# One-hots for the graph tables: sixteen nodes per VectorE instruction in a ring of two, slots read in PSUM

**Profiler page.** How to read it: one execution, slowest core, us unless ns; L and a number is a source line. 1 busy time by engine, 2 the same in 40 slices (tenths; PEclk the granted TensorE clock), 3 DMA queues, 4 the chain that set the end, 5 groups by cost and what they waited for, 6 DMA issues and landing times. The chain is left out here.

```text
span 4074.1 us, 51535 instructions
## 1 busy us (share of the span) xinstructions
PE 3078.1 (76%) x15611; PEld 2539.8 (62%) x15612; DVE 2366.1 (58%) x4114; ACT 1022.8 (25%) x1960; POOL 2059.6 (51%) x1783
## 2 busy tenths in 40 slices
PE   4446666666666565856989769999979996999698
PEld 2235555555555444645888657777759885788586
DVE  8457777777777554437999751111146666333433
ACT  1111111111111021212555423333325552000222
POOL 4677777777777535444864088878600000011333
PEclk8768888888888877988999969999989998999899
DMA  3478888878888673442666484556524442445433
GB/s 102 144 198 230 231 230 230 229 229 230 230 229 230 195 274 111 71 91 80 222 161 161 196 139 12 9 7 13 7 65 135 143 135 80 184 165 175 124 64 51
DMA packets 317792, 591.68 MB, mean 145 GB/s; under 512 B 100508, under 2 KB 221600, under 8 KB 308736
## 3 DMA queue, kind: packets, MB, share of 16 engines
q0 software_dynamic: 160880, 301.94, 34.8%
q1 hardware_dynamic: 137552, 235.63, 18.3%
q10 hardware_dynamic: 19264, 52.97, 4.2%
HBM read 428.73 MB, written 164.27 MB: 146 GB/s over the span
## 5 line engine op out<-in xcount | busy, mean ns | idle before, releaser
L2121 POOL DMA_INDIRECT gnn_got<-kv,gnn_index x928 | 880.1, 948 | 283.0 <-issue 272.9
L2182 PE MATMUL gnn_p_out<-gnn_got,gnn_ident 128*128 128x264 f32 x1856 | 586.9, 484 | 0.0
L2182 PEld LDWEIGHTS gnn_p_out<-gnn_got,gnn_ident 128*128 128x128 f32 x1856 | 446.0, 247 | 97.9
L2162 PE MATMUL gnn_p_stage<-gnn_q,gnn_scaled 128*128 x236 | 102.1, 521 | 470.8 <-issue 470.8
L2233 DVE TENSOR_TENSOR gnn_prod<-gnn_got,gnn_p_stage 128x2048 f32<-128x2048 f32 x116 | 265.4, 2288 | 214.7 <-DMA gnn_got<-kv,gnn_index 214.7
L2162 PEld LDWEIGHTS gnn_p_stage<-gnn_q,gnn_scaled 128*128 128x128 f32 x236 | 40.2, 213 | 518.5 <-issue 518.5
L2532 POOL DMA_INDIRECT count_table<-cell_of,cell_at x192 | 312.8, 1629 | 97.3 <-issue 53.7
L2532 POOL DMA_INDIRECT weight_table<-cell_of,cell_at x192 | 316.9, 1651 | 76.7 <-issue 47.2
L2698 PE MATMUL tables_p_pair<-tables_spread,tables_hot 128*128 128x100 f32 x2816 | 336.9, 279 | 16.5 <-DVE tables_spread L2672 16.4
L2698 PEld LDWEIGHTS tables_p_pair<-tables_spread,tables_hot 128*128 128x128 f32 x2816 | 324.3, 194 | 28.7 <-DVE tables_spread L2672 28.7
L799 DVE SCALAR_TENSOR_TENSOR ffn_acc<-ffn_pC,ffn_gates,ffn_acc 128x256 f32<-128x256 f32 x200 | 88.9, 480 | 395.9 <-PE ffn_pC L643 395.9
(11 more groups left out here) (450 smaller groups left out, 5332.5 us busy)
## 6 DMA issues: line engine op xcount, KB each, us to landing
slabs<-weight_table SPq DMA_DIRECT2D x25, 1600.0 KB, 6.9
weight_table<-tables_weight_slab SPq DMA_DIRECT2D x11, 3200.0 KB, 11.3
count_table<-tables_count_row SPq DMA_DIRECT2D x11, 3200.0 KB, 15.9
gnn_cell<-count_table ACTq DMA_DIRECT2D x50, 576.0 KB, 3.8
state<-gnn_out SPq DMA_DIRECT2D x116, 136.0 KB, 3.4
ffn_xs<-by_expert SPq DMA_DIRECT2D x60, 260.0 KB, 3.4
gnn_got<-kv,gnn_index POOLq DMA_INDIRECT x928, 3.8
gnn_cell<-count_table ACTq DMA_DIRECT2D x25, 448.0 KB, 3.4
```

Of the source, the lines that this page charges most:

```text
L2121: pool.indirect_dma_start(out=got[k][:, r, :], out_offset=None, in_=kv_dram, in_offset=rows_at(index[k][:, r:r + 1])).then_inc(gathered[k] ...
L2182: nc.tensor.matmul(p_out[k][:, 0:MSG], ident[:], got[k][:, r, MSG:2 * MSG], start=(r == 0), stop=False)
```

**Old kernel.**

| what | value |
|---|---|
| time, median of 3 | 4074.07 us (4073.79 to 4075.26) |
| profiled execution | 4075.71 us, its span 4074.1 us |
| products of the chunks (L2698), 2816 records of TensorE | start from 1893.7 to 2318.6 us |
| from 1890 to 2325 us, busy: VectorE, TensorE, ScalarE | 402.03, 384.57, 221.79 us |
| `hot` (L2670), 176 of 128x1024 | 1218 ns each |
| `spread` equal (L2668) and times weight (L2672), 176 each of 128x400 | 571 and 577 ns each |
| copies of the turned slots (L2659, L2660, L2661), 11 each | 281, 342 and 280 ns each |
| idle of VectorE ahead of L2668, all 176 | 6.4 us, of it 4.4 us in 8 waits for L2698 |
| last work of the pool engine in the phase | ends ahead of 2220 us |
| last store of the phase issued; next phase begins | 2326.53 us; 2339.78 us |

**Task.**

```python
edge_index = jnp.stack([src, dst])
...
x = x + _L2_gnn_ref(_layernorm(x, axis=-1), edge_index, L2_gnn_W, L2_gnn_b, L2_gnn_a, 3125)
...
x = x + _L3_gnn_ref(_layernorm(x, axis=-1), edge_weight, L3_gnn_W, L3_gnn_b, src, dst)

# in layer 2: sums over edges, here turned into a table of edge counts
row_sum = jax.ops.segment_sum(e, src, num_segments=n)
num = jax.ops.segment_sum(e[:, None] * h[dst], src, num_segments=n)
# in layer 3: a sum over edges with a weight, here a table of edge weights
msg = hw[src] * sym_norm[:, None]
agg = jax.ops.segment_sum(msg, dst, num_segments=n_nodes)
```

**Patch.** VectorE builds the one-hots of 16 nodes by each instruction. The ring has two buffers of 16 nodes in place of four of 8. TensorE waits for the one-hots once in 16 nodes and still works in chunks of 8; ScalarE's part is as before. The turned slots are no longer copied to SBUF: VectorE reads them in PSUM, in two banks that alternate between pairs, and the wait of TensorE for those copies is gone. The number that was added to the second tile's high part during one of the copies is now added once, in the phase before, by one instruction on 11 x 64 elements.

```diff
@@ find_slots, compute
             dve.drain()
+
+            seconds = high[:, 0:DENSE, :].rearrange("p (t two) s -> p t two s", two=2)[:, :, 1, :]
+            dve.tensor_scalar(seconds, seconds, float(TILES), None, ALU.add)
             find_cells(dve)
@@ table_phase
-    AHEAD = 4
+    WIDE = 2 * CHUNK
+    RING = 2
...
-        hot = [s.sb(f"hot{b}", [P, CHUNK, P]) for b in range(AHEAD)]
-        spread = [s.sb(f"spread{b}", [P, CHUNK, 2 * BOTH]) for b in range(AHEAD)]
+        hot = [s.sb(f"hot{b}", [P, WIDE, P]) for b in range(RING)]
+        spread = [s.sb(f"spread{b}", [P, WIDE, 2 * BOTH]) for b in range(RING)]
...
-        p_slot = s.ps("p_slot", [P, 512])
+        p_slot = [s.ps(f"p_slot{v}", [P, 512]) for v in range(2)]
...
-                pool.sem_inc(pairs_summed, AHEAD)
+                pool.sem_inc(pairs_summed, 2 * RING)
@@ vector, build
                     pick(i + 1)
-                    dve.tensor_copy(low_c[:], p_slot[:, 0:P])
-                    dve.tensor_scalar(high_c[:], p_slot[:, P:2 * P], second[:, 0:1], None, ALU.add)
-                    dve.tensor_copy(w_c[:], p_slot[:, 2 * P:3 * P])
-                    dve.drain().then_inc(slots_read, 1)
-                    for c in range(CHUNKS):
-                        at = slice(c * CHUNK, (c + 1) * CHUNK)
-                        to = spread[c % AHEAD]
-
-                        dve.wait_ge(pairs_summed, i * CHUNKS + (c + 1))
-                        dve.tensor_tensor(to[:, :, 0:BOTH], across_tiles(high_c[:, at], CHUNK, BOTH), counting(CHUNK, BOTH),
+                    low_c, high_c, w_c = (p_slot[v][:, j * P:(j + 1) * P] for j in range(3))
+                    for c in range(P // WIDE):
+                        at = slice(c * WIDE, (c + 1) * WIDE)
+                        to = spread[c % RING]
+
+                        dve.wait_ge(pairs_summed, i * CHUNKS + (2 * c + 2))
+                        dve.tensor_tensor(to[:, :, 0:BOTH], across_tiles(high_c[:, at], WIDE, BOTH), counting(WIDE, BOTH),
                                           ALU.is_equal)
-                        dve.tensor_tensor(hot[c % AHEAD][:], across_tiles(low_c[:, at], CHUNK, P), counting(CHUNK, P), ALU.is_equal)
+                        dve.tensor_tensor(hot[c % RING][:], across_tiles(low_c[:, at], WIDE, P), counting(WIDE, P), ALU.is_equal)
                         dve.drain()
-                        dve.tensor_tensor(to[:, :, BOTH:2 * BOTH], to[:, :, 0:BOTH], across_tiles(w_c[:, at], CHUNK, BOTH),
+                        dve.tensor_tensor(to[:, :, BOTH:2 * BOTH], to[:, :, 0:BOTH], across_tiles(w_c[:, at], WIDE, BOTH),
                                           ALU.mult).then_inc(hot_ready, 1)
@@ tensor, sum_pairs
-                    pe.wait_ge(slots_read, i + 1)
-                    turn_slots(i + 1)
+                    turn_slots(i + 1, 1 - v)
                     for c in range(CHUNKS):
-                        pe.wait_ge(hot_ready, i * CHUNKS + (c + 1))
+                        if c % 2 == 0:
+                            pe.wait_ge(hot_ready, i * (CHUNKS // 2) + (c // 2 + 1))
                         pe.wait_ge(pairs_read, i * CHUNKS + (c + 1))
+                        of, half = c // 2 % RING, c % 2 * CHUNK
                         for r in range(CHUNK):
                             at = p_pair[c % 2][:, r // HALF, r % HALF * 2 * BOTH:(r % HALF + 1) * 2 * BOTH]
-                            last = nc.tensor.matmul(at, hot[c % AHEAD][:, r, :], spread[c % AHEAD][:, r, :], start=True, stop=True)
+                            last = nc.tensor.matmul(at, hot[of][:, half + r, :], spread[of][:, half + r, :], start=True, stop=True)
@@ scalar, read
-                        act.wait_ge(pairs_summed, i * CHUNKS + (c + (AHEAD + 1)))
+                        act.wait_ge(pairs_summed, i * CHUNKS + (c + (2 * RING + 1)))
```

More of the change, by code:

```diff
@@ L2580, in table_phase @@
         slots_turned = s.sem("slots_turned")
-        slots_read = s.sem("slots_read")
         hot_ready = s.sem("hot_ready")
@@ L2642, in _ @@
                 dve.tensor_copy(ident16[:], ident[:])
-                dve.memset(second[0:P // 2, :], 0.0)
-                dve.memset(second[P // 2:P, :], float(TILES))
                 dve.drain().then_inc(ident_ready, 1)
@@ L2681, in _, with turn_slots @@
                 pe.wait_ge(ident_ready, 1)
-                def turn_slots(i):
+                def turn_slots(i, v):
                     pe.wait_ge(slots_picked, i + 1)
                     for j in range(3):
-                        last = nc.tensor.transpose(p_slot[:, j * P:(j + 1) * P],
+                        last = nc.tensor.transpose(p_slot[v][:, j * P:(j + 1) * P],
                                                    picked[:, j].rearrange("p t s -> p (t s)"), ident[:])
@@ L2706, in sum_pairs @@
                         last.then_inc(row_turned, 1)
-                turn_slots(0)
+                turn_slots(0, 0)
                 all_pairs(pe, sum_pairs)
```

**Outcome.** New time over old: 1.0032, so close to no change.

The changed kernel takes 4088.5 us (median of nine; 4080.24 to 4090.8), the kernel before 4074.43 us (4067.27 to 4078.82). The ratio is 1.0032, 95% interval 1.0022 to 1.0043: slower by about 14 us. One more execution of the changed kernel took 4102.02 us and is not among the nine; with it the median hardly moves. The profiled execution of the changed kernel spans 4086.9 us, 12.8 us more than the one before. The table phase, from the load of its identity matrix to the first load of the next phase, grew from 454.05 us (1885.73 to 2339.78) to 466.36 us (1884.49 to 2350.85), by 12.3 us, so nearly the whole difference of the two traces lies in it.

The account below looks back on a forecast made before the run. VectorE was taken to bound the table phase, with the coarser ring hiding most savings. Ten pairs +15 us, first pair -3.9, last product +1.8, extra addition +0.7: +13.6 us, so 4087 us, 8 times in 10 between 4072 and 4095.

Parts of the forecast that it names:

- each group of three instructions has a fixed part of 0.37 us: VectorE's table-phase builds: 0.37 us of 2.27 us per 8 nodes is fixed, so 16 nodes take 4.17 us, not 4.54.
- operands in PSUM cost nothing: VectorE's builds: a PSUM operand seems free, 2112 elements in 2354 ns being the same rate of 1.04 ns an element.
- the wait between pairs takes the gain: Between pairs: TensorE returns at 11.74 us, the buffer comes free at 15.52, and most of VectorE's saving never shows.
- The strongest way to a faster kernel: Between pairs: the buffer wait vanishes, eleven pairs lose up to 3.9 us each, about 4031 us; faster by over 0.2%: 0.10.
- Two terms of the sum: Table phase: ten pairs at about 1.5 us more, +15 us; the first pair, without the wait, gives back 3.9 us.
- The other term: First pair of the table phase: it has no wait between pairs and gives back 3.9 us.
- the forecast's 1.5 for the last pair: Table phase's end: the last of the ten pairs that were each put at about 1.5 us more.
- 1.8 for its second chunk: Table phase's end: the last pair's product ends 1.8 us later.
- The added instruction on 704 elements a partition: The extra addition that the change brings: it costs 0.7 us.

**Why the prediction was right.**

The time was forecast at 4087 us and measured at 4088.5 us, and it came about by the mechanism forecast. The main cause of the slowdown: VectorE got less work and gave it all back, and more, as a wait. In the middle of a pair 16 nodes take 4.16 us in place of 4.54, which over 88 builds is 33.4 us, and the copies that were left out are 10.2 us (11 x 0.93), 43.6 us less work. Against it the wait of VectorE for a free buffer rose from 4.4 to 60.1 us, 55.7 us more. That balance is +12.1 us, and in the traces VectorE's last one-hots end 10.6 us later from the phase's start (441.67 us, before 431.11); the 1.5 us between the two are small gaps that went, such as 2.0 us before in which VectorE stood ahead of a build without waiting for a buffer. What follows on the last one-hots takes 1.75 us longer (24.69 us, before 22.94), since TensorE has two chunks left to multiply. The two make the growth of the table phase, +12.3 us.

Point by point:

- That each group of three instructions has a fixed part of 0.37 us, whatever its size, and 16 nodes so take 4.17 us, held: 4.16 measured.
- That operands in PSUM cost nothing held. With the slots read in PSUM but still 8 nodes by each instruction, the instructions of 1024 elements took 1213 ns against 1218, and the kernel 4068.91 us against 4071.0.
- That the wait between pairs takes the gain held. Between pairs TensorE is away to turn the counts, and meanwhile VectorE fills its buffers and stands. TensorE comes back 11.46 us after the last one-hots (forecast 11.74, before 9.92), since two chunks wait on that signal, and VectorE is released at 15.25 us (forecast 15.52, before 11.88), since two must be multiplied before a buffer is free. With the turning of counts between pairs cut from 50 blocks to 2 in both kernels, the wait fell to 3.4 us and the change became a gain: 4031.51 us against 4066.46, and 38.1 us in the table phase. With three of the eight builds of a pair made as 8 and 8 nodes around the meeting of two pairs, the table phase fell by 20.5 us, and the kernel took 4066.43 us, 4.6 below the kernel before measured beside it, in place of 14.1 above. Both ends of the mechanism, the absence of TensorE and the grain of the signals, are so shown.
- The strongest way to a faster kernel, that this wait would vanish, did not come. What it would have been worth was put at 3.9 us a pair, some 43 us in all, and the short turning showed just that for a pair: nine pairs took 34.48 us each against 38.38 of the kernel before with the same cut. In all it showed 38.1 us, since the first and the last pair gave less.

Two terms of the sum were off, against each other, so the total is closer than its terms, which is luck. A pair was put at 40.5 us and 1.5 us over the pair before; nine pairs took 40.21 us each (1924.24 to 2286.17, between the instructions of VectorE that pick a pair's slots), 1.25 us over the 38.96 of before (1927.98 to 2278.66). The forecast was worked out from a pair of the slower of two kinds that alternate. In the kernel before TensorE is back 9.92 us after the last one-hots in it, and 9.01 us in the next one; in the changed kernel two successive intervals between the ends of the wait are 39.67 and 40.31 us.

The second pair of the phase, the first of these nine, stands out in the changed kernel, with 42.00 us and a wait of 7.34 us; the other eight took 39.99 us each. When TensorE came back there it ran at a granted clock of 0.50 (1933 to 1936 us, the level of 1.2 GHz), where at the return at 2137.41 it was 1.00. The kernel before had one such pair too, of 40.10 us, with 0.83 from 2204 to 2214 us. What lowered the clock at these returns and not at the others is open.

The other term is the first pair of the phase. It was said to have no wait and to give back 3.9 us, and it gave 2.5: the slots behind it are picked 42.25 us after the phase's start before and 39.75 after. TensorE did the first four chunks slowly, which held VectorE up for 1.61 us. The windows of that stretch in the changed kernel (us; busy time and instructions of TensorE, its weight loads, VectorE, ScalarE, the pool engine; granted clock; DMA share and GB/s) show the clock:

```profile
1893.00:1903.00 10.00, 9.18 (x64) 9.02 (x64) 8.24 (x7) 3.23 (x8) 7.56 (x9) 0.80 0.40 111
1903.00:1923.00 20.00, 18.32 (x155) 17.68 (x156) 19.63 (x16) 8.45 (x19) 15.13 (x17) 1.00 0.41 109
```

The granted clock is 0.80 on average in the first stretch and 1.00 after it; in its first 2.5 us it is 0.50, the level of 1.2 GHz. The first 64 records of products take 9.18 us, where the 64 from 2137.41, at a granted clock of 1.00, take 7.32. Before the stretch TensorE had turned slots for less than 2 us and waited 7.72 us ahead of them and 3.34 us behind. The kernel before had such a stretch too, at 0.74, but there VectorE, with room for chunks of 8 in four buffers, had no wait in the first pair.

The end of the phase was right: from the last pick of slots to the next phase it takes 64.68 us against 61.12, 3.56 more, where the forecast's 1.5 for the last pair and 1.8 for its second chunk make 3.3. The added instruction on 704 elements a partition was put at 0.7 us and takes 0.48 from its start to that of the next. The phase itself began 1.24 us sooner in the trace after; that is less than single runs differ by, and no cause was looked for.

**What to carry to other kernels.**

When a ring of buffers keeps its size in bytes but gets fewer and larger parts, look at both sides of the consumer's longest absence: it comes back later by the extra part of the last piece, and it frees the first piece later by the same. Price the saved fixed parts against that. Work saved ahead of the release only lengthens the wait; what counts is what is saved behind it. Here that was 6 builds of 16 nodes at 0.38 us, 2.3 us a pair, bought with a release that came 3.4 us later in the pair traced (15.25 us after the last one-hots in place of 11.88). Large pieces in the steady stretch with small ones around the absence took back the loss, but brought no gain clear of noise over the kernel before (4066.43 us against 4071.0). A ring with more than two buffers of 16 nodes was not run.

**What the runs showed of the hardware that was not expected.**

The pool engine's instructions that issue indirect DMA got much shorter, though nothing was done to them. The groups of the gathers, before:

```profile
L2633 POOL DMA_INDIRECT right<-xt,tables_right_at x25 | 43.9, 1756 | 7.6 <-issue 7.6
L2633 POOL DMA_INDIRECT left<-xt,tables_left_at x25 | 42.4, 1698 | 14.1 <-issue 7.3 <-DMA tables_right_at<-in_dst 6.8
```

After:

```profile
L2632 POOL DMA_INDIRECT left<-xt,tables_left_at x25 | 23.7, 946 | 13.8 <-issue 7.3 <-DMA tables_right_at<-in_dst 6.5
L2632 POOL DMA_INDIRECT right<-xt,tables_right_at x25 | 23.6, 945 | 7.6 <-issue 7.6
```

They went from 1756 and 1698 ns to 945 and 946. The scatters behind them, 39 into each table, went from 1909 and 1898 ns to 1551 and 1554. With the slots read in PSUM and still 8 nodes by each instruction the gathers are 946 and 945 ns as well, so it is the place of the operands and not the size of the instructions. Before, each of VectorE's three instructions of a build read two tensors in SBUF; since the change one of the two is in PSUM. "GPSIMD Engine Reference" of the Trainium skill, section Specifications, says that the pool engine's way to SBUF is shared with VectorE and contended for by VectorE's instructions with two inputs in SBUF; these traces agree, with the numbers above. It brought nothing here: the pool engine was done with the phase's work at 2207 us before and at 2138 us after, and the phase ended at 2339.78 and 2350.85 us. VectorE's own instructions became 3 to 6 ns shorter each by the move to PSUM.
